# One causal moving average of a linear-attention block: diagonal matmuls on TensorE against four scalar taps on VectorE

### Which function is being tuned?

```python
def _causal_dwconv_silu(x, w):
    k = w.shape[1]                       # 4 taps
    l = x.shape[1]
    xp = jnp.pad(x, ((0, 0), (k - 1, 0), (0, 0)))
    out = sum((w[:, j] * xp[:, j:j + l, :] for j in range(k)))
    return jax.nn.silu(out)

q = _causal_dwconv_silu(hs @ Wq.T, wq_conv)
k = _causal_dwconv_silu(hs @ Wk.T, wk_conv)
v = _causal_dwconv_silu(hs @ Wv.T, wv_conv)
...
o_d, _S = _delta_rule_chunkwise(qd, kd, vd, bd)     # 256 x 256 state per head, in chunks
ema_out = jnp.transpose(_ema(vd, gamma), (0, 2, 1, 3))
o = (1.0 - mix) * o_d + mix * ema_out
```

### Which lines change?

The second value tile of each unit (tile 5 of `pre`) no longer goes through TensorE. VectorE makes its moving average in float32, in four steps that each multiply a shifted view of the tile by one tap, held as a column of scalars, and add it to a buffer `cvt` (the first only multiplies). ScalarE's SiLU reads `cvt` in place of a PSUM bank. The four steps have places of their own on VectorE, the SiLU of that tile moves from place 0.778 to 0.870 on ScalarE, and waits that were on the second product of `pe_V` are on the first, or on the SiLU. The diagonal matrices of that tile are still made.

```diff
-    ar.alloc("spare", 4096, U)
+    g.d["cvt"] = ar.alloc("cvt", 512, U, F32)
+    ar.alloc("spare", 3072, U)
...
     ('V', 0): (-2, 0.793, None, 0.776, None),
-    ('V', 1): (-2, 0.823, None, 0.778, None),
+    ('cv', 0): (-2, None, 0.740, None, None),
+    ('cv', 1): (-2, None, 0.775, None, None),
+    ('cv', 2): (-2, None, 0.797, None, None),
+    ('cv', 3): (-2, None, 0.846, None, None),
+    ('V', 1): (-2, None, None, 0.870, None),
...
 def dve_halo(g, V, n):
 
     if n > 0:
-        V.wait_ge(g.pe_V.sem, g.pe_V.at(n - 1, 1))
+        V.wait_ge(g.pe_V.sem, g.pe_V.at(n - 1, 0))
...
+def dve_cv(g, V, n, j):
+
+    if j == 0:
+        V.wait_ge(g.v_P.sem, g.v_P.at(n, 5))
+        if n > 0:
+            V.wait_ge(g.a_V.sem, g.a_V.at(n - 1, 1))
+    else:
+        V.wait_ge(g.v_cv.sem, g.v_cv.at(n, j - 1))
+    col = 12 * (2 * UNITS[n][0] + 1) + 8 + j
+    x, w = g.pre[:, 2580 + j:3092 + j], g.cwv[:, col:col + 1]
+    if j == 0:
+        op = V.tensor_scalar(out=g.cvt, in0=x, scalar1=w, scalar2=None, op0=ALU.mult)
+    else:
+        op = V.scalar_tensor_tensor(out=g.cvt, in0=x, scalar=w, in1=g.cvt, op0=ALU.mult, op1=ALU.add)
+    op.then_inc(g.v_cv.sem, g.v_cv.up(n, j))
+
+
 def act_V(g, A, n, ct):
-    A.wait_ge(g.pe_V.sem, g.pe_V.at(n, ct))
+    if ct == 0:
+        A.wait_ge(g.pe_V.sem, g.pe_V.at(n, 0))
+    else:
+        A.wait_ge(g.v_cv.sem, g.v_cv.at(n, 3))
     if n >= 2:
         A.wait_ge(g.pe_vt.sem, g.pe_vt.at(n - 2))
         A.wait_ge(g.v_mt.sem, g.v_mt.at(n - 2, 3))
-    A.activation(out=g.vt[n % 2][:, 512 * ct:512 * (ct + 1)], in_=g.PS[g.rot.place["V", n, ct]][:, 0:512],
+    A.activation(out=g.vt[n % 2][:, 512 * ct:512 * (ct + 1)],
+                 in_=g.PS[g.rot.place["V", n, 0]][:, 0:512] if ct == 0 else g.cvt,
                  func=AF.Silu).then_inc(g.a_V.sem, g.a_V.up(n, ct))
```

### Where does the old version spend its time?

The page is one execution under the profiler, slowest core; times in us unless marked ns, Lnnn a source line. Parts: engine busy times, 40 slices in busy tenths (PEclk is TensorE's granted clock), DMA queues, the critical chain, the costliest instruction groups (busy, mean ns, idle before and its releaser), DMA issues.

```text
span 1100.3 us, 21116 instructions; the slowest of 8 cores (1093.0 to 1100.3 us)
## 1 busy us (share of the span) xinstructions
PE 981.5 (89%) x6505; PEld 522.9 (48%) x6505; DVE 507.0 (46%) x1233; ACT 534.6 (49%) x879; POOL 306.9 (28%) x421
## 2 busy tenths in 40 slices
PE   3999999999999999889624989999999999999990
PEld 1455555566565655555312434444444444444440
DVE  3456676777767677776562542121202021102452
ACT  2567676767767777678844602222222222131352
POOL 1123334444543332222101022121303130321144
PEclk9999999999999999999855999999999999999995
DMA  9984899866796652447699998989898989894893
GB/s 249 165 96 58 108 121 112 107 82 81 103 113 89 85 79 40 145 146 246 232 308 281 251 193 194 199 216 194 197 202 192 210 181 224 170 267 124 287 357 156
DMA packets 40539, 188.68 MB, mean 171 GB/s; under 512 B 5226, under 2 KB 5226, under 8 KB 31088
## 3 DMA queue, kind: packets, MB, share of 16 engines
q0 software_dynamic: 23728, 101.50, 55.7%
q1 hardware_dynamic: 16704, 85.81, 23.7%
HBM read 219.53 MB, written 67.11 MB: 261 GB/s over the span
## 4 chain that ended last, share of the span: by engine, by line
PE 79%; issue 5%; DMA 5%; DVE 5%; POOL 3%; ACT 2%; DVEq 0%; SPq 0%; POOLq 0%; ACTq 0%
PE ps L1510 20%; PE ps L1536 17%; PE ps L523 14%; PE ps L568 5%; PE ps L1033 4%; PE ps L600 3%; PE ps L793 2%; PE ps L803 2%; DMA AR<-x1s,idxc 2%; DMA AR<-accd,idxc 2%; PE ps L897 1%; PE ps L944 1%; PE ps L1443 1%; DMA AR<-hsT 1%; PE ps L951 1%
## 5 line engine op out<-in xcount | busy, mean ns | idle before, releaser
L1510 PE MATMUL ps<-AR 128*128 128x512 bf16 x1024 | 227.8, 381 | 1.4 <-ACT AR L1621 1.4
L1536 PE MATMUL ps<-AR 128*128 128x512 bf16 x992 | 223.4, 382 | 2.6 <-ACT AR L1653 2.3
L523 PE MATMUL ps<-AR 128*128 128x512 bf16 x768 | 182.7, 381 | 0.1
L1536 PEld LDWEIGHTS ps<-AR 128*128 128x128 bf16 x992 | 94.9, 98 | 112.3 <-issue 6.9
L1510 PEld LDWEIGHTS ps<-AR 128*128 128x128 bf16 x1024 | 93.9, 98 | 111.8 <-issue 4.4
L1653 ACT ACTIVATE AR<-ps 128x512 bf16<-128x512 f32 x128 | 75.1, 597 | 147.2 <-PE ps L1510 143.7
L1621 ACT ACTIVATE AR<-ps 128x1024 bf16<-128x1024 bf16 x32 | 32.7, 1024 | 181.3 <-PE ps L1443 156.2
L523 PEld LDWEIGHTS ps<-AR 128*128 128x128 bf16 x768 | 71.7, 98 | 72.8 <-issue 2.8
L1574 DVE TENSOR_SCALAR AR<-ps,gcol 128x512 f32<-128x512 f32 x48 | 33.8, 746 | 138.6 <-PE ps L1536 138.6
L1697 POOL DMA_INDIRECT accd<-AR,idxc x24 | 38.1, 1587 | 151.2 <-DVE AR L1574 100.4
L557 DVE CAST AR<-ps 128x512 bf16<-128x512 f32 x96 | 65.7, 685 | 31.0 <-PE ps L523 30.7
(11 more groups left out here) (201 smaller groups left out, 1537.4 us busy)
## 6 DMA issues: line engine op xcount, KB each, us to landing
w<-w POOLq DMA_DIRECT2D x56, 512.0 KB, 10.6
AR<-w POOLq DMA_DIRECT2D x28, 1024.0 KB, 20.8
AR<-w SPq DMA_DIRECT2D x28, 1024.0 KB
AR<-w SPq DMA_DIRECT2D x8, 2048.0 KB, 17.1
AR<-hs SPq DMA_DIRECT2D x16, 512.0 KB, 5.2
accd<-AR SPq DMA_DIRECT2D x16, 512.0 KB, 2.9
AR<-accd SPq DMA_DIRECT2D x16, 512.0 KB, 10.2
x1s<-AR SPq DMA_DIRECT2D x16, 256.0 KB, 2.5
```

The costliest lines, as they stand in the source:

```text
L523: mm = T.matmul(ps[:, 0:512], w[:, kk, 128 * (i % 2):128 * (i % 2 + 1)], g.hs_fm[b][:, 512 * kk:512 * (kk + 1)], start=(kk == 0), stop=(kk ...
L1510: mm = T.matmul(ps[:, 0:512], w1[:, kk, 128 * (m % 4):128 * (m % 4 + 1)], xe[:, KTOP * kk:KTOP * (kk + 1)], start=(kk == 0), stop=(kk == 7))
L1536: mm = T.matmul(pss[nh][:, 0:512], g.h_fm[kk][:, 128 * tm:128 * (tm + 1)], w2[:, kk % 4, 512 * nh:512 * (nh + 1)], start=(kk == 0), stop=( ...
```

### What were the times without the change?

| | before |
|---|---|
| time, median of 3 | 1103.13 us (1101.98 to 1242.35) |
| the profiled execution | 1101.89 us, span 1100.3 us (slowest of 8 cores: 1093.0 to 1100.3) |
| TensorE matmul busy | 981.5 us, 89% of the span, 6505 matmuls |
| VectorE busy | 507.0 us, 46% |
| ScalarE busy | 534.6 us, 49% |
| GpSimd busy | 306.9 us, 28% |
| chain that ended last | PE 79%, issue 5%, DMA 5%, DVE 5%, POOL 3%, ACT 2% |
| diagonal products of v (line 600) | 128 matmuls, the first at 38.9 us and the last at 445.8 us |

### What did the forecast say?

The prediction took TensorE, busy 98.45 of 100 us, as the bound, waiting on the recurrence's chain through VectorE: 16 times 1.3 us is 21 us, 1103 + 21 = 1124 us. It predicted 1123 us, range 1107 to 1131.

### What happened to the run time?

The edit cost 3.1% of the run time.

| | before | after |
|---|---|---|
| time, median | 1102.56 us | 1135.95 us |
| ratio | | 1.0306, 95% interval 1.0282 to 1.0329 |
| slowest core's span | 1100.3 us | 1133.8 us |

The kernel is slower by 3.1%, in the direction forecast, but the time lies above the range. The first fence is from the page of the kernel after: span, busy times, the granted clock in 40 slices, and the shares by engine of the chain that ended last.

A forecast was written before the change was run, and what follows sets the result against it.

The forecast's parts named there:

- the step forecast: In each unit's recurrence, three taps queued on VectorE ahead of the copy make the state product come 1.3 us later.
- let the first tap start 0.60 us after the cast: On VectorE, the cast of tile 5 starts at 231.26 and frees the engine at 231.86; tap 0 runs until 232.51.
- 16 times 1.3 us is 21 us: 1103 + 21: Over 16 units, the state product's 1.3 us delay adds 21 us to 1103 us, giving 1124 us.
- would save about 14 us: On TensorE, removing four 512-column matmuls, about 0.87 us a unit, would by itself save about 14 us over 16 units.
- the other side named in the forecast, 1091 us: TensorE finds the chain's results in time, keeping most of the 14 us: about 1091 us; no separate chance given.
- the fourth tap would fall into idle time: On VectorE, the one tap not ahead of the copy falls into the engine's idle time.
- nothing would be given back behind the chain: Behind the state product TensorE has work without a gap, so none of the 1.3 us a unit is recovered.

### Why was the prediction wrong in size?

**The main cause is the place of the taps in VectorE's queue.** In each unit three of the four taps stand ahead of the copy through which the recurrence goes on, and the state product behind that copy came 3.98 us after the residual's product instead of 2.66 us: 1.32 us in each unit, 15 x 1.32 = 19.8 us from the first to the last unit. That was the step forecast (1.3 us a unit, from the pitches of the operations in the queue), and it held. Shown twice over: with all four taps moved behind the copy the distance was 2.37 us and the units took as long as before; with the taps in their places and the products also kept on TensorE the distance was again 3.98 us and the time 1128.4 us. VectorE's average load does not decide it: behind the copy the same added work cost about 0.2 us a unit. The Trainium skill's page "TensorE: Matmul & The Clock Gate", section "Architectural detail: the array is 16× 32×32, not 1× 128×128", calls VectorE's queue strictly first in, first out; the trace agrees, as in one unit the product that the copy reads ran at 242.57 us and the copy stood behind a tap until 244.26.

That the 1.3 us came out so closely was in part luck. The forecast let the first tap start 0.60 us after the cast ahead of it and last 0.65 us; it started 0.86 us after the cast, whose result it waits for, and the next operation followed after 0.40 us. The two errors of 0.25 us cancel.

**The step that failed is the sum, "16 times 1.3 us is 21 us: 1103 + 21".** It took the waiting TensorE at full clock and the rest of the kernel as untouched. Two terms were missing.

- The clock in the units, about 8 us on the slowest core. TensorE now waits about 2.2 us in three pieces in each unit, and behind some of these stretches its granted clock falls to half, 1.2 GHz, for a while: the next projection took 2.98 instead of 1.89 us, and the unit 29.4 us where it took 28.0 on a core without the fall. The slowest core had seven such falls in its units; in the kernel before no core had more than one. Behind the first 84 us there were 42 on the eight cores and none before; with the products kept as filler under the same chain there were 26. All 42 began among the three waits or at most 1.1 us behind the last of them, and none of these waits was longer than 1.04 us. So that a fall comes of the waiting is borne out; which unit gets one differs from core to core, and why stays open. The Trainium skill's page "TensorE: Matmul & The Clock Gate", section "A second HAM failure mode: psum-queue depth-cycling", says of another kernel that frequent short idle times between groups of matmuls made the clock swing; the trace agrees, with waits of 0.97, 0.99 and 0.34 us ahead of the fall at 216 us.
- The stretch behind the units, 5 us, of which 2 to 3 are later loads and the rest is the clock again. The change also moved a wait: the loads of the residual input for the output projection waited for the SiLU that follows the taps. They went out 2.6 us behind the last unit's sum of squares instead of 0.9 us ahead of it, and TensorE waited 2.4 us on the slowest core, 3.1 us on another, for the first bank; with two falls of the clock in that stretch it took 96.7 us instead of 91.8. With only that wait removed the cores with two falls took 94.1 to 94.3 us there and those with none 91.3 to 91.4, and the ratio to the kernel before fell from 1.0306 to 1.0263. The wait was part of the change, among the lines that only swap a semaphore, and the forecast didn't price it.

19.8 + 8 + 5 = 32.8 us, and the two spans differ by 33.5.

**That the removed products "would save about 14 us" by themselves was wrong as well.** Left out with nothing in their place they shortened a unit's chain by 0.3 us, not 0.87, and the whole kernel took 1105.2 us (ratio 1.0020, the later loads included). TensorE was busy for 98.45 us of 100 in the units, but this block ran while the chain went through VectorE; without it TensorE waited 0.41 us for the residual and 0.34 us for VectorE's step of the iteration (line 838). This also decides the other side named in the forecast, 1091 us: even with the taps out of the way and the loads freed, the kernel takes 1104.95 us, as long as before. The units without products and taps took about 4 us less than before, and the taps behind the copy took some 3 of them back.

**That the fourth tap would fall into idle time, and that nothing would be given back behind the chain, held:** from the state product to the next projection it was 1.61 us before and after.

### What carries over to other kernels?

Before work goes to an engine with idle time, write down its queue around the new operations and find the next serial step behind them: each operation ahead of it delays it by its full pitch, less what that step would have waited for its input anyway (0.39 us here), however idle the engine is on average; and work removed from a 98% busy engine gains only up to the next wait of that chain. Price the swapped waits of a diff too, above all those ahead of a load. Add to a new wait on TensorE what it may cost in clock; here it was some 8 us in the units on top of 20.

### What was not expected of the hardware?

TensorE's granted clock fell to half behind waits that were short one by one (0.97, 0.99 and 0.34 us within 4 us) in a stretch that ran at 1.00 before, and each fall lengthened a unit by 1.3 to 1.4 us. A first tap that only multiplies took 510 ns, against 737 ns for one that also adds a float32 buffer.
